# Value projection of four batches: the last context rows in one stationary tile

**Profile.** The page is one execution under the profiler, slowest core; times in us unless marked ns, Lnnn a source line. Parts: engine busy times, 40 slices in busy tenths (PEclk is TensorE's granted clock), DMA queues, the critical chain, the costliest instruction groups (busy, mean ns, idle before and its releaser), DMA issues. The chain is left out here.

```text
span 3005.6 us, 47872 instructions
## 1 busy us (share of the span) xinstructions
PE 2889.4 (96%) x14607; PEld 2432.4 (81%) x14607; DVE 1834.9 (61%) x3596; ACT 1560.8 (52%) x4121; POOL 1314.5 (44%) x1266
## 2 busy tenths in 40 slices
PE   8899999999999999999974999999999999999998
PEld 7688888888888888888863878878787878878786
DVE  6567677676676776766754464654647464554633
ACT  4455555555555555555533555555555555555553
POOL 1433333333334333333324646565564646555452
PEclk9999999999999999999986999999999999999999
DMA  7211021111211121111102333342433334233322
GB/s 253 76 57 56 22 78 52 50 56 36 64 59 42 56 69 39 52 56 42 43 29 92 113 109 104 106 129 80 128 106 105 122 98 129 94 116 97 120 71 74
DMA packets 166050, 246.59 MB, mean 82 GB/s; under 512 B 37289, under 2 KB 82577, under 8 KB 165959
## 3 DMA queue, kind: packets, MB, share of 16 engines
q1 hardware_dynamic: 148551, 197.09, 20.7%
q0 software_dynamic: 17408, 48.48, 5.2%
HBM read 186.69 MB, written 60.75 MB: 82 GB/s over the span
## 5 line engine op out<-in xcount | busy, mean ns | idle before, releaser
L32 PE MATMUL psum<-wh,hT 128*128 128x512 f32 x3072 | 724.8, 393 | 20.0 <-DVE wh L1697 19.9
L1175 POOL TENSOR_TENSOR probs<-exp_scores,inv_sums 128x512 f32<-128x512 f32 (+1 forms) x512 | 348.9, 703 | 820.0 <-PE psum L630 461.2
L32 PEld LDWEIGHTS psum<-wh,hT 128*128 128x128 f32 x3072 | 577.9, 189 | 145.3 <-DVE wh L1697 19.5
L32 PE MATMUL psum<-xb,wa 128*128 128x512 f32 x2688 | 622.7, 390 | 13.6 <-POOL xb L1824 11.6
L32 PEld LDWEIGHTS psum<-xb,wa 128*128 128x128 f32 x2688 | 505.6, 188 | 121.0 <-issue 14.4
L824 ACT ACTIVATE exp_scores<-psum,neg_max 128x154 f32<-128x154 f32 x1024 | 384.4, 392 | 77.5 <-DVE neg_max L931 75.2
L32 PE MATMUL psum<-wo,attnT 128*128 128x512 f32 x1536 | 414.1, 405 | 1.5 <-DVE attnT L913 1.4
L32 PE MATMUL psum<-xT,wq 128*128 128x512 f32 x1536 | 383.3, 398 | 5.7 <-PEq L97 4.2
L32 PEld LDWEIGHTS psum<-xT,wq 128*128 128x128 f32 x1536 | 288.4, 189 | 74.6 <-issue 4.5
L32 PEld LDWEIGHTS psum<-wo,attnT 128*128 128x128 f32 x1536 | 271.4, 189 | 47.2 <-DVE attnT L913 1.8
L32 PE MATMUL psum<-probsT,values 128*128 128x512 f32 x1152 | 280.4, 397 | 0.2
(11 more groups left out here) (185 smaller groups left out, 4174.9 us busy)
## 6 DMA issues: line engine op xcount, KB each, us to landing
w_raw<-in_L_ffn_w_dram SPq DMA_DIRECT2D x256, 256.0 KB, 2.8
w_raw<-in_L_ffn_w_dram SPq DMA_DIRECT2D x64, 512.0 KB, 4.5
x_in<-in_x_dram SPq DMA_DIRECT2D x16, 1024.0 KB, 5.2
partial<-in_x_dram SPq DMA_DIRECT2D x64, 256.0 KB, 2.7
x_dram<-x SPq DMA_DIRECT2D x16, 1024.0 KB, 5.2
out_dram<-x SPq DMA_DIRECT2D x16, 1024.0 KB, 7.3
values_dram<-stage SPq DMA_DIRECT2D x8, 640.0 KB, 4.7
keys_dram<-stage SPq DMA_DIRECT2D x4, 1232.0 KB, 8.0
```

The lines of the kernel that those rows point to most:

```text
L32: ins = pe.matmul(out, stationary(s), moving(m), start=first and n == 0, stop=last and n == len(PASSES) - 1, skip_group_check=added)
L1175: ins = pool.tensor_tensor(probs[:, cols].rearrange("p (h n) -> p h n", n=wide)[:, :, 0:n], exp_scores[:, u % 2, :, first:first + n], inv_ ...
```

**Timings so far.**

- median of three runs: 3010.64 us (3004.98 to 3011.39)
- the profiled execution: 3007.3 us, span 3005.6 us
- TensorE busy: 2889.4 us (96%)
- VectorE, ScalarE, GpSimd busy: 61%, 52%, 44%
- setup (first matmul of the attention): until 80.49 us
- granted clock of TensorE, mean: 0.984

**Task.**

```python
def _L0_xattn_ref(x, context, Wq, Wk, Wv, Wo, bo):
    q = (x @ Wq).reshape(b, n, h, d).transpose(0, 2, 1, 3)
    k = (context @ Wk).reshape(b, -1, h, d).transpose(0, 2, 1, 3)
    v = (context @ Wv).reshape(b, -1, h, d).transpose(0, 2, 1, 3)
    sim = jnp.einsum('bhid,bhjd->bhij', q, k) * scale
    attn = jax.nn.softmax(sim, axis=-1)
    out = jnp.einsum('bhij,bhjd->bhid', attn, v)
    out = out.transpose(0, 2, 1, 3).reshape(b, n, h * d)
    return out @ Wo + bo
...
x = x + jnp.tanh(g_xattn[0]) * _L0_xattn_ref(_layernorm(x, axis=-1), ctx_768, Wq, Wk, Wv, Wo, bo)
x = x + jnp.tanh(g_ffn[0]) * _L0_ffn_ref(_layernorm(x, axis=-1), router_w, w1, w2)
```

**Modification.** The remainder rows of all four batches stand side by side, at 32-row steps, in one stationary tile of 128, and are projected once for all 1,024 columns (step L, two banks) after the full tiles. Their result goes to a DRAM tensor of its own, `lasts_dram`, with one row of 2,048 values for each context row, and the attention stage reads the 64 columns of a head from it. The value steps V are two instead of four, each with two batches. The splits of pieces 6 and 8 (the first half of Wq and the first half of Wo) move from VectorE to GpSimd, and piece 7 is treated ahead of the first V.

```diff
-    VN = 2 * 4 * DH + 2 * DH
+    VN = 2 * 4 * DH
+    LN = 2 * INNER
...
+    lasts_dram = nc.dram_tensor("lasts_dram", (B, 32, LN), F32, kind="Internal").ap()
...
-    ctx_last = sb(stack, "ctx_last", [P, 2, CC, B, 4, 32], F32R)
-    STAGE = max(B * KN, QUADS * VN)
+    ctx_last = sb(stack, "ctx_last", [P, 2, CC, B, 32], F32R)
+    BV = QUADS * VN
+    STAGE = max(B * KN, 2 * BV, LN)
...
+    POOL_PIECES = (6, 8)
...
-             ("W", 6), ("V", 0), ("W", 7), ("V", 1), ("W", 8), ("V", 2), ("W", 9), ("V", 3))
+             ("W", 6), ("W", 7), ("V", 0), ("W", 8), ("V", 1), ("W", 9), ("L", 0))
...
+                    if n in POOL_PIECES:
+                        sp.wait_ge(raw_split_pool, POOL_PIECES.index(n) + 1)
+                    else:
+                        sp.wait_ge(raw_split, n + 1 - sum(k < n for k in POOL_PIECES))
                     load_piece(n + 2)
...
+            elif what == "V":
+                for c in range(2):
+                    sp.wait_ge(bank_lo, USES * (QUADS + n) + 2 * c + 2)
+                    sp.dma_start(values_dram[2 * n + c].rearrange("q p n -> p q n"),
+                                 stage[:, n % 2, c * BV:(c + 1) * BV].bitcast(F32).rearrange(
+                                     "p (q n) -> p q n", q=QUADS)).then_inc(stored[n % 2], 16)
             else:
...
+                sp.wait_ge(bank_lo, USES * step_of(what, n) + uses(what))
+                sp.dma_start(lasts_dram.rearrange("b r n -> (b r) n"), stage[:, 0, 0:LN].bitcast(F32)).then_inc(stored[0], 16)
...
+        def split_piece(n):
+            flat, w, _ = piece_views(n)
+            pool.wait_ge(raw_hi, n + 1)
+            pool.tensor_tensor(w(LO), flat, w(HI).bitcast(F32), ALU.subtract).then_inc(raw_split_pool, 1)
+
+        split_piece(6)
         pool.wait_ge(stats0_ready, 1)
         pool.tensor_tensor(rstd0[:, :], var_eps0[:, :], half_neg[:, :], ALU.pow).then_inc(rstd0_ready, 1)
+        split_piece(8)
...
                         src = ctxT[:, s, c, :].bitcast(F32).rearrange("p (b m) -> p b m", b=B)[:, :, P:M]
-                        for j in range(4):
-                            dve.tensor_copy(ctx_last[:, s, c, :, j, 0:REM], src).then_inc(last_ready, 1)
+                        dve.tensor_copy(ctx_last[:, s, c, :, 0:REM], src).then_inc(last_ready, 1)
...
-        pe.wait_ge(last_ready, 8 * CC)
-        for b in range(B):
+        for n in range(2):
             for m in range(USES):
-                half, last = m // 2, m % 2
-                if b == 0:
+                b, half = 2 * n + m // 2, m % 2
+                if n == 0 and m < 2:
                     pe.wait_ge(raw_split, V_PIECE + half + 1)
-                pe.wait_ge(bank_lo, USES * (QUADS + b - 1) + m + 1)
+                pe.wait_ge(bank_lo, USES * (QUADS + n - 1) + m + 1)
                 for c in range(CC):
-                    rows = (lambda s: ctx_last[:, s, c, b, :, :].rearrange("p j n -> p (j n)")) if last else (
-                        lambda s: ctxT[:, s, c, M * b:M * b + P])
-                    ins = split_matmul(pe, psum[:, 4 + m, :], rows,
+                    ins = split_matmul(pe, psum[:, 4 + m, :], lambda s: ctxT[:, s, c, M * b:M * b + P],
                                        lambda s: wv[:, s, c, 512 * half:512 * (half + 1)], c == 0, c == CC - 1)
                 ins.then_inc(bank_ready, 1)
+        pe.wait_ge(last_ready, 2 * CC)
+        for m in range(2):
+            pe.wait_ge(bank_lo, USES * (step_of("L", 0) - 1) + m + 1)
+            for c in range(CC):
+                ins = split_matmul(pe, psum[:, 4 + m, :], lambda s: ctx_last[:, s, c, :, :].rearrange("p b n -> p (b n)"),
+                                   lambda s: wv[:, s, c, 512 * m:512 * (m + 1)], c == 0, c == CC - 1)
+            ins.then_inc(bank_ready, 1)
...
+            lasts = lasts_dram[bass.ds(b, 1), :, :].rearrange("b r (s h d) -> (b r) s h d", s=2, h=HEADS)
             for j in range(4):
                 rows, col = slice(32 * j, 32 * j + 32), P * (j // 2) + DH * (j % 2)
                 sp.dma_start(values[rows, q, VL:VQ].bitcast(F32).rearrange("p (s n) -> p s n", s=2)[:, :, col:col + DH],
-                             src[rows, 8 * DH:VN].rearrange("p (s n) -> p s n", s=2)).then_inc(values_loaded[q], 16)
+                             lasts[:, :, 4 * q + j, :]).then_inc(values_loaded[q], 16)
```

More of the change, by code:

```diff
@@ L110, in setup_block @@
     (B, M, KC, CC, INNER, D, E, T) = [env[k] for k in ("B", "M", "KC", "CC", "INNER", "D", "E", "T")]
-    (RT, RL, ROWS, REM, PAIR, KN, VN) = [env[k] for k in ("RT", "RL", "ROWS", "REM", "PAIR", "KN", "VN")]
-    ctx_in, keys_dram, values_dram, x1_dram, slots_dram = [env[k] for k in (
-        "ctx_in", "keys_dram", "values_dram", "x1_dram", "slots_dram")]
+    (RT, RL, ROWS, REM, PAIR, KN, VN, LN) = [env[k] for k in ("RT", "RL", "ROWS", "REM", "PAIR", "KN", "VN", "LN")]
+    ctx_in, keys_dram, values_dram, lasts_dram, x1_dram, slots_dram = [env[k] for k in (
+        "ctx_in", "keys_dram", "values_dram", "lasts_dram", "x1_dram", "slots_dram")]
     x_in, xT, x_tiles = env["x_in"], env["xT"], env["x_tiles"]
@@ L136, in setup_block @@
     raw_loaded = [sem("raw_loaded0"), sem("raw_loaded1")]
-    raw_hi, raw_split = sem("raw_hi"), sem("raw_split")
+    raw_hi, raw_split, raw_split_pool = sem("raw_hi"), sem("raw_split"), sem("raw_split_pool")
     consts_set, consts_shaped = sem("consts_set"), sem("consts_shaped")
@@ L152, in setup_block, with uses, step_of, stored_by @@
     V_PIECE = 4
+    POOL_PIECES = (6, 8)
     ORDER = (("W", 0), ("W", 1), ("K", 0), ("W", 2), ("K", 1), ("W", 3), ("W", 4), ("K", 2), ("W", 5), ("K", 3),
-             ("W", 6), ("V", 0), ("W", 7), ("V", 1), ("W", 8), ("V", 2), ("W", 9), ("V", 3))
-    assert len(pieces) == 10 and QUADS == 4 and B == 4
+             ("W", 6), ("W", 7), ("V", 0), ("W", 8), ("V", 1), ("W", 9), ("L", 0))
+    STEPS = [step for step in ORDER if step[0] != "W"]
+    assert len(pieces) == 10 and QUADS == 4 and B == 4 and B * 32 == P
     USES = 4
-    def stored_by(n):
-        return 16 * (min(n, QUADS) // 2 + 2 * (max(n - QUADS, 0) // 2))
+    def uses(what):
+        return 2 if what == "L" else USES
+    def step_of(what, n):
+        return STEPS.index((what, n))
+    def stored_by(k):
+        return sum(32 if STEPS[j][0] == "V" else 16 for j in range(k % 2, k, 2))
     def piece_views(n):
@@ L189, in _ @@
                 if n + 2 < len(pieces):
-                    sp.wait_ge(raw_split, n + 1)
+                    if n in POOL_PIECES:
+                        sp.wait_ge(raw_split_pool, POOL_PIECES.index(n) + 1)
+                    else:
+                        sp.wait_ge(raw_split, n + 1 - sum(k < n for k in POOL_PIECES))
                     load_piece(n + 2)
@@ L197, in _ @@
                              stage[:, n % 2, 0:B * KN].bitcast(F32).rearrange("p (b n) -> p b n", b=B)).then_inc(stored[n % 2], 16)
-            else:
[L199 to L203, removed]
+            elif what == "V":
[4 more added lines that the diff above has]
+                                     "p (q n) -> p q n", q=QUADS)).then_inc(stored[n % 2], 16)
+            else:
+                sp.wait_ge(bank_lo, USES * step_of(what, n) + uses(what))
+                sp.dma_start(lasts_dram.rearrange("b r n -> (b r) n"), stage[:, 0, 0:LN].bitcast(F32)).then_inc(stored[0], 16)
             if (what, n) == ("K", 1):
@@ L208, in _ @@
         sp.wait_ge(misc_stored, 32)
-        for s in stored:
-            sp.wait_ge(s, stored_by(QUADS + B))
+        for k in range(2):
+            sp.wait_ge(stored[k], stored_by(len(STEPS) + (len(STEPS) - k) % 2))
     @block.gpsimd
@@ L230, in _ @@
                            pattern=[[1, P]], channel_multiplier=-1).then_inc(consts_shaped, 1)
-        pool.memset(ctx_last[:, :, :, :, :, :].rearrange("p s c b j n -> p (s c b j n)").bitcast(F32), 0.0).then_inc(last_zeroed, 1)
+        pool.memset(ctx_last[:, :, :, :, :].rearrange("p s c b n -> p (s c b n)").bitcast(F32), 0.0).then_inc(last_zeroed, 1)
+        def split_piece(n):
[3 more added lines that the diff above has]
+        split_piece(6)
         pool.wait_ge(stats0_ready, 1)
         pool.tensor_tensor(rstd0[:, :], var_eps0[:, :], half_neg[:, :], ALU.pow).then_inc(rstd0_ready, 1)
+        split_piece(8)
     def key_part(q, m, s):
@@ L238, in key_part, with value_part, last_part, part @@
         return stage[:, q % 2, 0:B * KN].rearrange("p (b s i m) -> p b s i m", b=B, s=2, i=2)[:, 2 * hb:2 * hb + 2, s, i, :]
-    def value_parts(b, m, s):
-        half, last = m // 2, m % 2
[L244 to L249, removed]
+    def value_part(n, m, s):
+        c, half = m // 2, m % 2
+        to = stage[:, n % 2, c * BV:(c + 1) * BV].rearrange("p (q n) -> p q n", q=QUADS)[:, 2 * half:2 * half + 2, :]
+        return to[:, :, 4 * DH * s:4 * DH * (s + 1)], psum[:, 4 + m, :].rearrange("p (q n) -> p q n", q=2)
+    def last_part(m, s):
+        return stage[:, 0, INNER * s + 512 * m:INNER * s + 512 * (m + 1)], psum[:, 4 + m, :]
```

(28 more changed lines are left out.)

**After the run.** New time over old: 0.9962, so close to no change.

The changed kernel takes 2998.12 us (median of seven runs, 2995.27 to 3000.55). The kernel before took 3009.71 us beside it (seven runs, 3004.98 to 3011.39). The ratio is 0.9962 with a 95% interval of 0.9950 to 0.9974, so it is faster by 0.38%. The profiled execution took 2996.39 us, its span 2994.6 us.

What follows compares the result with a forecast made beforehand. The prediction took TensorE, running without a gap, to bound the value projection in the setup, with the queue near its limit. Sum: 3010.6 - 12.6 + 3 = 3001 us, range 2995 to 3007.

Steps and rivals of the forecast that it cites:

- ten groups of 2.1 us instead of sixteen: Value projection on TensorE, 40.6 to 74.3 us: two remainder groups replace eight, 6 x 2.1 = 12.6 us less.
- 3 us off the 12.6: Setup: not all of TensorE's 12.6 us comes through; the sum adds 3 us back.
- an end of the setup near 71 us: Barrier before the attention: falls 9 to 10 us earlier; the attention began at 80.49 us before.
- the traffic could not end before about 71 us: Setup's queue, 38 to 82 us: same store bytes, 75% busy, so 33 us at full share.
- delay the first load of Wo by some 3 us: Setup: GpSimd splits piece 6 in an estimated 5.2 us against 2.29 on VectorE, delaying this load.
- the second split on GpSimd behind the norm: Setup: GpSimd's split of piece 8 lies behind the norm but ahead of the barrier only.
- The strongest one: Setup: queue, late Wo load and new order stall evictions; barrier only 3 us earlier, 3007.5 us; no separate chance given.
- A slow remainder load in the first attention rounds: Attention start: remainder load with rows 8 KB apart in DRAM holds up first rounds; needed for a slower kernel, chance 0.03.

**Why the prediction was right.**

**The main cause: 54 matmuls less on TensorE.** The forecast was that the value projection is bound by TensorE without a gap, and that ten groups of 2.1 us instead of sixteen take 12.6 us off it. That is the measured cause. With the six groups put back into the changed kernel, their results unread and all else as changed, the ratio to the kernel before was 0.9998 (0.9989 to 1.0008), and the attention began at 80.57 us (80.49 before the change, 70.46 after it). Without them the ratio was 0.9962 (0.9950 to 0.9974). The larger evictions, the fewer copies and the splits on GpSimd, which that kernel has too, brought no measurable gain by themselves. Whether the shorter work on TensorE would have come through with the old small evictions was not run.

**What did not come through.** The forecast took 3 us off the 12.6. Between the start of the value projection and the attention 39.88 us became 30.73, 9.15 less, so 3.5 us were lost, in two places.

The first is TensorE's wait of 1.43 us ahead of the second value step. The copy of the second half of Wq stands ahead of the evictions of the first value step, ScalarE waited 1.47 us for that half to land, and VectorE's split of it took 3.43 us instead of 2.29.

The second is 2.04 us between the transposes of x and the attention, 8.19 us where it was 6.15. The last store was issued 0.4 us later behind the start of the transposes than before, and landed in 4.7 us instead of 3.1, because it carries 1 MB instead of 640 KB and had other stores ahead of it. With the six groups put back the same 1 MB landed in 3.9 us on a queue that had been idle, so an estimated 0.8 us are the size and 0.8 us the stores ahead.

The value projection itself began 0.88 us earlier in the trace after. Over eight traces that start lay between 37.0 and 41.8 us, so this part cannot be put down to the change. Together: 12.6 - 3.5 + 0.9 = 10.0 us, the shift of the attention's start. The forecast was an end of the setup near 71 us, 9 to 10 us earlier.

**The queue.** The forecast held the queue to be near its limit, so that the traffic could not end before about 71 us. It did come near its limit: from 40 to 68 us its share rose from 87.3% to 102.3%. But the bytes ended at 70.0 us, with a pause behind 65.3 us, so that bound did not set the end. The last store set it, 4.7 us from issue to landing, and its issue was set by VectorE, which worked without a pause from 58.98 us until it had written the remainder's low parts at 65.2 us. That a bound of about 71 us and a barrier at 70.2 us lie so close is partly luck.

An additional store of 1.57 MB shows how little room the loads had left. It left the kernel before unchanged (ratio 0.9993, 0.9983 to 1.0002), although its queue then was at 98.1% from 40 to 68 us. In the changed kernel it delayed the load of the first half of Wo, whose copy stands ahead of the evictions of the second value step: the copy began at 58.92 instead of 53.15 us, TensorE waited 4.35 us for banks, and the attention began at 74.94 instead of 70.46 us. The ratio was 0.9977 (0.9966 to 0.9988). Without the additional store TensorE found these banks free, so this load was no part of the 3.5 us. A last store of half the size, with its other half moved forward to 26 us, landed in 2.6 us instead of 4.7. But VectorE, again without a pause, finished the remainder 2.9 us later, and the attention began at 71.30 us.

**The splits and the new order.** The forecast let the split of the first half of Wq on GpSimd, estimated at 5.2 us against 2.29 on VectorE, delay the first load of Wo by some 3 us. The split took 4.63 us and the load was issued at 46.90 us instead of 45.10, 1.8 us later: right in kind and too large, and without a cost for TensorE. The forecast put the second split on GpSimd behind the norm. In fact VectorE's norm overlapped with it, and it took 2.23 us instead of 1.92, at the very end of the chain that leads to the last store. For the early copy of the second half of Wq it named no price, and that is what TensorE waited for. These two parts alone, on the kernel before, made it slower (ratio 1.0011, 1.0001 to 1.0021), with waits of 2.00 and 1.08 us on TensorE. With both splits back on VectorE the changed kernel took the same time (0.9967, 0.9954 to 0.9979). The size of the lost term came out right, 3.5 us against 3, but it was made of other parts than those the forecast named, and that is luck.

**The rivals.** The strongest one, a barrier only 3 us earlier because queue and evictions stall, would have given 3007.5 us. Stalls exist, 1.43 us and 2.04 us, but together they are about a quarter of the 12.6 us and not three quarters. A slow remainder load in the first attention rounds did not show: the attention took 1507.2 us, against 1507.5. The measured 2998.12 us lies 3 us below the forecast of 3001. The setup gives 10.1 us of the 11.0 between the two spans, and the rest is within what runs of one kernel differ by (2995.27 to 3000.55 us).

**What to carry to other kernels.**

Where one engine runs without a gap, work taken off it comes through until something else ends last, so look up what that will be before naming the gain. Here it was the chain behind the last matmul: VectorE's norm, split and evictions, and then the last store, which had grown from 640 KB to 1 MB. It took back 2 us of 12.6. Test for room by adding to both sides of the change. The same 1.57 MB cost nothing before and 4.5 us at the attention's start after, and no share of busy time says that: the side on which they cost nothing was at 98.1% with them. A split moved to an idle engine brought nothing here, and it can slow both engines.

**What the runs showed of the hardware.**

VectorE's instructions that work on SBUF alone stand still while a GpSimd subtraction runs, even on other tensors. The norm (four `tensor_scalar` of 512 columns, SBUF to SBUF) took 1.92 us before, and 6.22 us from 59.33 us on beside a GpSimd subtraction of 4.70 us from 60.10 us on. The 4.30 us more are nearly the length of that one instruction. The subtraction of piece 7 took 3.43 us instead of 2.29 where its first 1.29 us lay beside GpSimd's, and 2.29 us where GpSimd was idle. Subtractions that read PSUM kept their time: one of 512 columns took 0.69 us from 58.98 us on, within GpSimd's from 55.53 to 60.17. It holds the other way too: GpSimd's `pow` for the norm (128 by 4 elements) took 3.02 us from 54.72 us on in the kernel before, beside VectorE's split of 2.29 us from 54.54 us on, and 1.05 us in the changed kernel. The Trainium skill, "SBUF — State Buffer", section "SBUF: two separate sides", describes a port pair that the two engines share as a lock held for a whole instruction, where the loser blocks. For a VectorE instruction it names a two-port mode or two SBUF inputs as the condition. The traces agree, also in that the subtraction from PSUM was not held up.

The queue moved 404 GB/s (56 to 60 us of the changed kernel) and 409 GB/s (60 to 64 us), mostly stores to DRAM. The Trainium skill, "DMA: Bandwidth & Descriptors", section "Specifications", has a fabric ceiling of 435 GB/s, which these rates stay under, and about 358 GB/s as the limit of HBM for one core, worked out there as half of a stack's 716 GB/s. The rates of this kernel, which runs on one core, pass that limit, and for it the measurement decides.
